# A routed tile with its x transposes moved ahead of gate/up, on TensorE and VectorE

## The edit

On TensorE the routed tile's order becomes h transposes, x transposes, gate/up, down, and the waits for the copied x (`xT_ready`) and for the loaded rows (`g_in`) stand at its head. On VectorE `x_copy(i+2)` comes ahead of `gated(i+1)`; `take_rows(i+2)` stays behind both.

```diff
+            def rows_in(i, m, r):
+                pe.wait_ge(g_in[r % 4], 32 * m + 16 * (r // 4 + 1))
+
             def x_transpose(i, m, r):
-                pe.wait_ge(g_in[r % 4], 32 * m + 16 * (r // 4 + 1))
                 for c in range(2):
                     last = t.transpose(ps[:, XB, c * P:(c + 1) * P], xg[:, r % 4, c * P:(c + 1) * P], idf[:, :])
                 last.then_inc(sig["x_tr"], 1)
...
             def gate_up(i, m, r, e):
                 w = r % 2
                 x = xT[:, w, :]
-                pe.wait_ge(sig["xT_ready"], i + 1)
...
# TensorE, tile(i, m, r)
+                if nx:
+                    pe.wait_ge(sig["xT_ready"], nx[0] + 1)
+                if nx2:
+                    rows_in(*nx2)
                 h_transpose(i, m, r)
+                if nx2:
+                    x_transpose(*nx2)
                 if nx:
                     gate_up(*nx, expert[1])
-                if nx2:
-                    x_transpose(*nx2)
                 down(i, m, r, expert[0])
...
# TensorE, ahead of the tiles
+            rows_in(0, 0, 0)
             x_transpose(0, 0, 0)
             late_down(B - 1)
             pe.wait_ge(sig["hs_b"], B)
             expert[0] = expert_of(0)
+            pe.wait_ge(sig["xT_ready"], 1)
+            rows_in(1, 0, 1)
             gate_up(0, 0, 0, expert[0])
             x_transpose(1, 0, 1)
...
# VectorE, tile(i, m, r)
+                if nx2:
+                    x_copy(*nx2)
                 if nx:
                     gated(*nx)
                 if nx2:
-                    x_copy(*nx2)
                     take_rows(*nx2)
```

## The program it belongs to

```python
x = x + xattn(layernorm(x), ctx, ctx)        # 32 query heads, 8 kv heads, 16 x 128 tokens, D = 256
x = x + moe(layernorm(x))                    # 32 experts, top 6, F = 176

def _moe_block(x2d, ...):
    scores = softmax(x2d @ wg_router.T); topk_w, topk_idx = top_k(scores, 6)
    topk_w = topk_w / (sum(topk_w) + 1e-20)
    xe = zeros((E, C, D)).at[flat_idx, safe_pos].add(x_rep)      # rows of each expert, C = 768
    g = einsum('ecd,edf->ecf', xe, w_gate)
    u = einsum('ecd,edf->ecf', xe, w_up)
    ye = einsum('ecf,efd->ecd', silu(g) * u, w_down)
    y = sum(ye[flat_idx, safe_pos] * vmask * topk_w)
    sh = (silu(x2d @ ws_gate) * (x2d @ ws_up)) @ ws_down
    return y + sh
```

## The kernel as it stood

| what | value |
|---|---|
| device time, median of 3 (lowest, highest) | 657.46 us (656.25, 658.07) |
| profiled execution: its own time, its span | 656.74 us, 654.9 us |
| PE busy over the span | 594.7 us (91%) |
| 305 to 640 us: PE busy, PEld busy | 330.18 us, 234.79 us |
| 305 to 640 us: DVE busy, ACT busy | 119.43 us, 133.93 us |
| 305 to 640 us: granted TensorE clock | 1.00 |
| 480 to 500 us: the chain that ended last | PE alone |
| L697 (x transposes) x256, mean of one | 273 ns |
| L710 (gate/up) x512, mean of one | 484 ns |
| L979 (x copy) x128, mean of one | 417 ns |

### Its profile

How to read it: one execution, slowest core, us unless ns; L and a number is a source line. 1 busy time by engine, 2 the same in 40 slices (tenths; PEclk the granted TensorE clock), 3 DMA queues, 4 the chain that set the end, 5 groups by cost and what they waited for, 6 DMA issues and landing times.

```text
span 654.9 us, 15461 instructions
## 1 busy us (share of the span) xinstructions
PE 594.7 (91%) x3719; PEld 401.6 (61%) x3720; DVE 317.8 (49%) x1148; ACT 334.4 (51%) x770; POOL 371.8 (57%) x490
## 2 busy tenths in 40 slices
PE   3789999999998687799999999999999999999970
PEld 2345666666565342786777777777777777777750
DVE  4667777777777564542333333333333333333320
ACT  4587777777778655124443434434434434344330
POOL 6224666666666737523555565555565555655562
PEclk9989999999999979899999999999999999999995
DMA  3445666666666637434556555565555556563206
GB/s 106 126 131 162 208 208 208 204 212 212 217 221 232 219 125 265 156 105 100 96 103 102 96 98 101 99 103 102 98 102 97 98 98 101 99 106 68 55 11 128
DMA packets 76906, 88.03 MB, mean 134 GB/s; under 512 B 19280, under 2 KB 67152, under 8 KB 76624
## 3 DMA queue, kind: packets, MB, share of 16 engines
q1 hardware_dynamic: 53520, 57.27, 29.5%
q0 software_dynamic: 23360, 30.46, 24.7%
HBM read 47.81 MB, written 46.14 MB: 143 GB/s over the span
## 4 chain that ended last, share of the span: by engine, by line
PE 83%; ACT 4%; DVE 3%; DMA 3%; issue 2%; POOL 2%; SPq 0%; POOLq 0%; DVEq 0%; ACTq 0%
PE ps L710 26%; PE ps L787 9%; PE ps L789 8%; PE ps L733 6%; PE ps L939 5%; PE ps L778 4%; PE ps L697 4%; PE ps L742 3%; PE ps L859 3%; PE ps L819 3%; PE ps L689 3%; PE ps L854 2%; PE ps L826 2%; ACT pr_or_xT_sg L572 2%; PE ps L903 1%
## 5 line engine op out<-in xcount | busy, mean ns | idle before, releaser
L710 PE MATMUL ps<-wgu_s,pr_or_xT_sg 128*128 x512 | 184.9, 484 | 0.0
L487 POOL DMA_INDIRECT out<-qT_or_xg_yy,ixa x64 | 99.4, 1554 | 91.5 <-ACT qT_or_xg_yy L661 58.6
L1020 DVE TENSOR_TENSOR at_n2T_or_h<-pr_or_xT_sg,ps 128x176 f32<-128x176 f32 x128 | 43.4, 339 | 204.5 <-ACT pr_or_xT_sg L553 204.5
L487 POOL DMA_INDIRECT acc<-qT_or_xg_yy,ixa x64 | 99.4, 1553 | 64.6 <-ACT qT_or_xg_yy L661 46.1
L710 PEld LDWEIGHTS ps<-wgu_s,pr_or_xT_sg 128*128 128x128 f32 x512 | 86.8, 189 | 43.8 <-issue 0.2
L661 ACT ACTIVATE qT_or_xg_yy<-ps,wj 128x256 f32<-128x256 f32 x128 | 60.7, 474 | 100.8 <-PE ps L789 90.0
L1100 DVE TENSOR_REDUCE nm<-ps 128x4 f32<-128x512 f32 x128 | 87.3, 685 | 35.2 <-PE ps L819 34.6
L572 ACT ACTIVATE pr_or_xT_sg<-ps 128x512 f32<-128x512 f32 x128 | 75.0, 598 | 36.6 <-PE ps L859 35.6
L553 ACT ACTIVATE pr_or_xT_sg<-ps 128x176 f32<-128x176 f32 x128 | 40.6, 318 | 100.8 <-PE ps L710 100.8
L787 PE MATMUL ps<-wdn_s,n_rem_or_hT 128*128 x256 | 76.6, 381 | 0.6 <-ACT n_rem_or_hT L669 0.6
L789 PE MATMUL ps<-wdn_s,n_rem_or_hT 128*128 x256 | 76.1, 379 | 0.0
(11 more groups left out here) (158 smaller groups left out, 870.4 us busy)
## 6 DMA issues: line engine op xcount, KB each, us to landing
qT_or_xg_yy<-slot_rows SPq DMA_DIRECT2D x128, 146.0 KB, 2.4
wgu_s<-wgu SPq DMA_DIRECT2D x16, 704.0 KB
wdn_s<-wdn SPq DMA_DIRECT2D x32, 256.0 KB
slot_rows<-ones SPq DMA_DIRECT2D x32, 128.0 KB
xq<-x SPq DMA_DIRECT2D x16, 128.0 KB
xr<-x SPq DMA_DIRECT2D x16, 128.0 KB, 2.2
out<-x SPq DMA_DIRECT2D x16, 128.0 KB, 1.7
n_transposed<-at_n2T_or_h SPq DMA_DIRECT2D x16, 128.0 KB
```

The costliest lines, as they stand in the source:

```text
L487: g.indirect_dma_start(acc_d[r % 2], bass.IndirectOffsetOnAxis(ap=ixa[:, r:r + 1], axis=0), yy[:, r % 4, :], None, bounds_check=T - 1, oob ...
L710: last = t.matmul(ps[:, GB + w, 0:GU], x[:, c * P:(c + 1) * P], wgu_s[:, bass.ds(e, 1), c, :].rearrange("p a f -> p (a f)"), start=(c == 0 ...
```

## On the chip

Slower: a run takes 0.95% more time than it did.

| | before | after |
|---|---|---|
| device time, median of 19 (lowest, highest) | 657.04 us (651.2, 663.22) | 661.47 us (657.89, 666.33) |
| profiled execution: its own time, its span | 656.74 us, 654.9 us | 659.68 us, 657.9 us |
| period of a routed tile (chain rows) | 2.65 us | 2.68 us |
| 305 to 640 us: DVE busy, granted clock | 119.43 us, 1.00 | 130.24 us, 1.00 |

The changed kernel is slower: the ratio is 1.0095, with a 95% interval of 1.0065 to 1.0124, so about 6 us, and 4 to 8 us by the interval. The ratio compares fast runs alone (16 of the 19 before, all 19 after), so it is a little larger than that of the medians.

What follows compares the result with a forecast made beforehand. TensorE's issue bounds the kernel, with the gate/up, silu, product, h load loop right beside it; that loop sets the new period. At least +0.05 us a tile (+6 us), perhaps 0.1 to 0.15 (+13 to +19): 665.5 us, range 657 to 678.

Steps and rivals of the forecast that it cites:

- 0.05 us a tile at least: Routed tile: next h load at 504.02 against 503.97, so +0.05 us a tile, +6 us in 128 tiles.
- the loop gate/up, silu, product, h load: Routed tile, from gate/up's end (503.03) to the h load (503.97): 0.94 us, said to set the new period.
- this loop had almost no slack before the change: Kernel before: x transposes (0.22 us) and down (0.86) fill just the loop's 0.94 us beside TensorE's issue.
- a local gap of 0.17 us in TensorE's row: Ahead of gate/up's load, behind the x copy; its return would cut TensorE's own issue from 2.65 to about 2.48 us.
- the four transposes take 0.44 us: Tile's head: four transposes from 501.46; gate/up's load can start 0.11 us before their end, at 501.79.
- the prediction's sum: Transposes 0.44 us from 501.46, load at 501.79, 1.29 to gate/up's end, 0.94 to the next h load: 504.02.
- 0.1 to 0.15 us a tile if loads or addresses cost more: Loads between four short transposes or gate/up's addresses costing a little more: 0.1 to 0.15 us a tile, +13 to +19 us.
- VectorE's earlier copy would not delay the product: On VectorE the earlier x copy ends before silu does, so the product should not be delayed.
- Its way to a faster kernel: The 0.94 us shrinks by 0.1, as TensorE held the h load: 2.60 us, about 651 us; faster by over 0.3%: 0.12.

## Review

### Why the prediction was right, and where it was right for a wrong reason

The change made the kernel slower by 0.95% (ratio 1.0095, 1.0065 to 1.0124; 657.04 to 661.47 us). The main cause is the two waits that it moved to the head of TensorE's tile, for the copied x and for the loaded rows. They stand on the path from VectorE's product to TensorE's load of it, and that path, through gate/up, silu, product, h transposes, x transposes and gate/up again, sets the period of a tile after the change. With the same order of work but the two waits behind the h transposes, the period fell from 2.684 to 2.620 us and the kernel took 656.0 us, 0.9956 times the kernel before, which took 659.27 us beside it (0.9911 to 1.0001). The waits cost 0.064 us a tile; without them the period of the new order is 0.026 us shorter than that of the old one (2.646 us), though its time is not clear of it. The sum of both, +0.038 us in 128 tiles, is 4.9 us, within the 4 to 8 us that the ratio gives.

Point by point:

- The forecast was slower, 665.5 us in a range of 657 to 678, from 0.05 us a tile at least. Measured: 661.47 us and 0.038 us a tile. Direction and range held; the size was a little high.
- It said that the loop gate/up, silu, product, h load (0.94 us of it behind gate/up) would set the new period: it did. In the changed kernel with the product cut to half of its columns, the product took 0.09 us less and the period fell by 0.092 us, from 2.684 to 2.592, with TensorE's work unchanged.
- It said that this loop had almost no slack before the change: wrong. The kernel before was set by the other branch behind the product, the x copy, which the prediction took for a local gap of 0.17 us in TensorE's row. With the x copy of the kernel before cut to half of its columns (0.42 to 0.28 us) the period fell by 0.133 us, from 2.646 to 2.513, and the h load still lay under down. So the branch through the h load had 0.13 us of slack at least. With VectorE's half of the change alone (x copy ahead of the product, TensorE as before) this branch set the period, 2.618 us with a product that ended 0.20 us later than before; without that delay it would need about 2.42 us, so its slack was about 0.23 us (an estimate from these periods and that delay).
- It let the four transposes take 0.44 us and gate/up start behind them, with 0.14 us ahead of them from the h load to its first matmul as before: 0.47 us from the first h load to gate/up's load, where the changed kernel took 0.387. This term of the sum was too large by about 0.08 us, by the same misreading: in the kernel before, the transposes stood behind down, not behind their load. There 0.252 us passed from the first h load to the second h transpose (median); with TensorE idle it is 0.167 us, in every kernel in which the product came late. By the prediction's sum the new order without extra waits would be +0.05 us a tile; measured, it is -0.026.
- It allowed 0.1 to 0.15 us a tile if loads or addresses cost more, but had no term for the waits, though the diff named them. They cost +0.064 us. This and the step above, with opposite signs, left the total near the forecast: that the direction and the size came out is in good part luck, and no proof of the terms.
- It said that VectorE's earlier copy would not delay the product: right with the x transposes ahead of gate/up; the product started 0.35 us after silu's start before and after. With VectorE's half of the change alone, it did delay it by 0.20 us, and the kernel took 658.24 us, 0.998 times the kernel before (0.9939 to 1.0022).
- Its way to a faster kernel was a period of 2.60 us and 651 us, if the product had not held the load. A period of 2.62 us did come, for another reason, once the two waits were moved.

Why a wait costs although what it waits for is long there: in the changed kernel the x copy ended at 503.48, and the h load that waits for it started near 505.04 (502.36 and one period of 2.68), 1.6 us later. What costs is where the wait for the late product ends up. In the kernel before, the load carried it alone, and started 0.053 us after the product. With three waits at the head, that for the product went to a 51 ns instruction of TensorE's sequencer ahead of the load: 0.116 us. With the wait for the product named first of the three, it went to register arithmetic with one more instruction behind it: 0.208 us, a period of 2.776 us and 673.87 us. With TensorE's half of the change alone (VectorE copies x behind the product, as before), the three waits stood at the head as in the changed kernel, but the late one was that for the copied x: where the load itself carried it, it started 0.053 us after the copy, and where register arithmetic did, 0.21 to 0.22 us. So it is not the number of waits that costs, but what stands between the late one and the load.

The Trainium skill, "Perfetto Trace Analysis", section "Sequencer-only Instruction (DRAIN, etc)", says that the sequencer fetches its next instruction only when such an instruction has waited, run and pushed its update, and that the wait is not part of the profiled time. The trace agrees in this: the instruction's row shows 51 ns, and the load's start moved by 63 ns.

### What to carry to other kernels

When an engine waits for one late thing and for several early ones, let the first instruction that needs the late thing wait for it alone, and put the early waits behind it, at their users; look in the trace for which instruction carries the late wait. Draw the whole loop between engines before costing a reorder: of two branches that leave the same instruction, shorten one (half a copy, half a product) and see which moves the period. A pair of transposes that takes 0.41 us in the chain of waits, where another pair of the same shape takes 0.22, holds a wait, though the chain gives all of it to the engine.

### What the runs showed of the hardware

- Wait placement alone moved the kernel between 656.0 and 673.87 us with the same work in the same order: 0.053, 0.116 and 0.208 us from the product's end to the h load, as the load, a 51 ns instruction ahead of it or register arithmetic ahead of it carried the late wait.
- A pair of transposes on an idle TensorE starts sooner behind its weight load than the kernel before suggested: the second h transpose started 0.167 us after the first h load, against 0.252 us where both stood behind down. The Trainium skill, "TensorE: Matmul & The Clock Gate", section "Architectural detail: the array is 16× 32×32, not 1× 128×128", says that a matmul can begin before its weight load has completed. The rows agree in that the first h transpose is recorded at 502.39, 0.03 us into a load of 0.14 us; but the ends of a profile's matmuls are modelled, and a load's may be too, so this is no proof.
- In the kernel before, the wait of gate/up for the copied x was carried by its address arithmetic (46 ns), so 0.13 us passed from the copy's end to the load; from the product to the h load, which carries its wait itself, it was 0.05 us. With TensorE's half of the change alone, an h load that carried the wait for the same copy itself started 0.053 us after it. That all of the 0.08 us between them is this arithmetic was not tested by itself.
